# Values' products in two blocks a group, with new merge weights and filling matmuls

## The edit

The last two of the three blocks of products become one, which is issued where the last one was. The products themselves stay the same. Some weights are shifted between neighbouring ticks with almost the same sums, which sets a new merge order, and the counts of filling matmuls change: 47 for one sequence by the new `WARM`.

```diff
-    MXU, TU, QUADS = 11, 10, 3
+    MXU, TU, QUADS = 11, 10, 2
...
-    FFN_W = [3.5, 3.82, 3] + [1.38] * 8 + [1.49, 0.49, 2.49, 1.38, 1.38, 0.65, 1.38, 1.1, 1.38, 1.79, 3.19, 2.08]
+    FFN_W = [3.5, 3.82, 3, 1.38, 1.38, 0.59, 2.17] + [1.38] * 4 + [1.49, 0.49, 2.49, 1.38, 1.38, 0.65, 1.38, 1.1, 1.38, 1.79, 1.64, 3.63]
...
-    MOE_W = [3.96, 3.1, 3.78, 4.13, 3.24, 2.99, 0.83, 1.3, 1.77] + [1.3] * 4 + [0.47, 2.13] + [1.3] * 6 + [0.8, 1.3, 0.55, 2.55] + [1.3] * 5 + [0.44, 2.16, 1.3, 1.3]
-    LINEAR_W = [3.5, 3.82, 2.76, 1.32, 0.73, 1.7, 2.27]
+    MOE_W = [3.96, 3.1, 3.78, 4.13, 3.24, 2.99, 0.83, 1.3, 1.08, 1.07, 2.22, 1.3, 1.3, 0.47, 2.13] + [1.3] * 6 + [0.23, 1.3, 0.38, 1.82, 1.33, 1.47, 1.11, 2.76, 1.3, 0.44, 0.82, 1.3, 2.64]
+    LINEAR_W = [3.5, 3.82, 2.76, 0.63, 1.42, 1.7, 2.27]
...
-    QUAD_END = (4, 6, 10)
+    QUAD_END = (4, 10)
...
-    WARM = dict(ffn=(0, 4, 2), attn0=(2, 0, 0), linear=(4, 3, 1), moe=(0, 0, 0), pre=(1, 2, 0), out=(0,), heads=(1, 0))
+    WARM = dict(ffn=(2, 5, 2), attn0=(1, 1, 0), linear=(2, 6, 1), moe=(0, 1, 0), pre=(1, 3, 0), out=(0,), heads=(1, 3))
```

## The program it belongs to

```python
x = x + 0.5 * L0_ffn(layernorm(x))          # 8 experts, the best 2 count
x = x + L0_attn(layernorm(x))               # one causal head of 128
x = x + 0.5 * L0_ffn(layernorm(x))
x = x + 0.5 * L1_ffn(layernorm(x))          # _attention, then _moe of 4 experts
x = x + L1_attn(layernorm(x))               # linear attention, no softmax
x = x + 0.5 * L1_ffn(layernorm(x))

def _attention(x, wq, wk, wv, wo):          # q, k with rotary angles
    ...
    scores = jnp.einsum('bhqd,bhkd->bhqk', q, k) / jnp.sqrt(jnp.float32(HEAD_DIM))
    causal = jnp.tril(jnp.ones((S, S), dtype=bool))
    scores = jnp.where(causal, scores, -jnp.inf)
    attn = jax.nn.softmax(scores, axis=-1)
    out = jnp.einsum('bhqk,bhkd->bhqd', attn, v)
    return out.transpose(0, 2, 1, 3).reshape(B, S, D) @ wo
```

## Where the time went without the edit

| what | before |
|---|---|
| time, median of 3 | 3803.87 us (3802.83 to 3807.02) |
| profiled execution's own time, its span | 3806.99 us, 3805.1 us |
| granted TensorE clock, mean over the span | 0.959 |
| PE busy | 3319.7 us (87%) |
| DVE busy | 2606.3 us (68%) |
| ACT busy, POOL busy | 1670.3 us, 1268.6 us |
| chain that ended last | PE 61%, DVE 21%, issue 8%, POOL 4%, ACT 4% |
| filling matmuls of one sequence, by `WARM` | 30 |

### Profiler output for the unedited kernel

The page is one execution under the profiler, slowest core; times in us unless marked ns, Lnnn a source line. Parts: engine busy times, 40 slices in busy tenths (PEclk is TensorE's granted clock), DMA queues, the critical chain, the costliest instruction groups (busy, mean ns, idle before and its releaser), DMA issues.

```text
span 3805.1 us, 72572 instructions
## 1 busy us (share of the span) xinstructions
PE 3319.7 (87%) x21293; PEld 1989.2 (52%) x21508; DVE 2606.3 (68%) x7331; ACT 1670.3 (44%) x3059; POOL 1268.6 (33%) x2337
## 2 busy tenths in 40 slices
PE   6788898889898998989989899897988979889897
PEld 4454555455554555545555455554555545555454
DVE  4676766757677576775767757777667675677764
ACT  2436344354443543445435444354443444434534
POOL 4224332343223432234322343233422334233333
PEclk8899999999999999999999999999999999999998
DMA  2110100101101011020110201101001010010110
GB/s 58 23 24 21 23 7 21 42 2 24 27 2 43 2 24 26 2 43 2 24 26 3 43 1 24 26 7 38 6 19 27 19 26 12 13 23 20 21 23 4
DMA packets 62097, 78.06 MB, mean 21 GB/s; under 512 B 8264, under 2 KB 55888, under 8 KB 60048
## 3 DMA queue, kind: packets, MB, share of 16 engines
q1 hardware_dynamic: 59760, 71.55, 8.8%
q10 hardware_dynamic: 1920, 1.57, 0.1%
HBM read 9.13 MB, written 4.19 MB: 4 GB/s over the span
## 4 chain that ended last, share of the span: by engine, by line
PE 61%; DVE 21%; issue 8%; POOL 4%; ACT 4%; DMA 1%; ACTq 1%; DVEq 1%; POOLq 0%; SPq 0%
PE bank L739 8%; PE bank L835 7%; PE bank L733 7%; DVE nmax L1401 6%; PE bank L751 6%; PE bank L821 5%; PE bank L619 5%; PE bank L629 5%; PE bank L783 3%; PE bank L577 3%; DVE stats L1156 2%; PE bank L784 2%; DVE work L1342 1%; POOL roots L1058 1%; ACT work L988 1%
## 5 line engine op out<-in xcount | busy, mean ns | idle before, releaser
L1401 DVE TENSOR_REDUCE nmax<-bank 128x1 f32<-128x512 f32 (+3 forms) x1408 | 841.5, 636 | 242.3 <-PE bank L784 228.7
L988 ACT ACTIVATE work<-bank 128x512 f32<-128x512 f32 x1280 | 727.1, 601 | 491.1 <-PE bank L821 363.1
L1124 POOL TENSOR_SCALAR_AFFINE_SELECT work<-work 128x256 f32<-128x256 f32 (+1 forms) x1280 | 468.9, 370 | 1032.5 <-ACT work L988 1018.9
L1089 POOL TENSOR_TENSOR work<-work 128x512 f32<-128x512 f32 x384 | 513.3, 1340 | 673.3 <-DVE work L1342 528.1
L821 PE MATMUL bank<-Qs,Ks 128*128 128x256 bf16 (+3 forms) x1928 | 429.6, 300 | 97.9 <-DVE nmax L1401 85.5
L1342 DVE SCALAR_TENSOR_TENSOR work<-work,bank 128x512 f32<-128x512 f32 x384 | 262.7, 684 | 320.9 <-PE bank L739 302.0
L751 PEld LDWEIGHTS bank<-w,work 128*128 128x128 f32 x3072 | 391.3, 191 | 152.4 <-issue 126.8
L783 PE MATMUL bank<-Ks,Qs 128*128 128x128 bf16 (+2 forms) x1536 | 389.5, 287 | 89.4 <-DVE nmax L1401 62.6
L733 PE MATMUL bank<-xT,w 128*128 128x512 f32 x768 | 414.6, 622 | 17.8 <-ACT work L947 14.8
L944 ACT ACTIVATE work<-bank 128x512 f32<-128x512 f32 x384 | 228.4, 595 | 448.2 <-PE bank L733 447.7
L739 PE MATMUL bank<-xT,w 128*128 128x512 f32 x768 | 405.3, 610 | 22.2 <-DVE work L1342 22.1
(11 more groups left out here) (161 smaller groups left out, 4134.6 us busy)
## 6 DMA issues: line engine op xcount, KB each, us to landing
Qs<-Qs SPq DMA_DIRECT2D x64, 288.0 KB
Qs<-q_part SPq DMA_DIRECT2D x96, 128.0 KB
Ks<-k_part SPq DMA_DIRECT2D x288, 32.0 KB
Kd<-Ks SPq DMA_DIRECT2D x32, 216.0 KB
Qs<-Qs SPq DMA_DIRECT2D x64, 96.0 KB
Xin<-in_x SPq DMA_DIRECT2D x16, 256.0 KB, 5.5
out_x<-X SPq DMA_DIRECT2D x16, 256.0 KB, 2.3
w<-in_w SPq DMA_DIRECT2D x3, 768.0 KB, 6.2
```

The source lines that it names most:

```text
L988: A(E[s][:, m % RING, :], bank[:, ring_bank(("t", (g, u)), s), :], ACT.Exp, scale=float(HD) ** -0.5).then_inc(e_ready[s].sem, 1)
L1089: G.tensor_tensor(gT[s][:, u % GR, :], upT[s][:, u % 2, :], h1T[s][:, u % 2, :], ALU.mult)\
L1124: G.affine_select(out=v, in_=v, compare_op=ALU.is_ge, fill=0.0, base=0, pattern=pat, channel_multiplier=-1).then_inc(e_masked[s].sem, 1)
L1401: V_.tensor_reduce(nmax[s][:, g % 2, heads[0]:heads[0] + c, t], src, AX_X, ALU.max, negate=True).then_inc(mx_used[s].sem, 1)
```

## Forecast, written ahead of the run

PE, busy 87% of the span, was taken to bound the kernel. 3804 - 19 (blocks) + 20 (fillers) - 30 (clock) = 3775 us, range 3735 to 3815 us.

## Timing with the edit

Slower: a run takes 0.71% more time than it did.

| what | before | after |
|---|---|---|
| time, median | 3805.4 us | 3834.1 us |
| ratio to before, 95% interval | | 1.0071 (1.0053 to 1.0088) |
| granted clock, mean | 0.959 | 0.962 |
| PE busy | 3319.7 us | 3334.3 us |
| ACT's wait for products before it copies the sums (L993) | 65.0 us | 100.2 us |

The kernel became slower by 29 us, 0.7%. (In both profiles a per cent of the matmul records is missing, 21293 and 21541 of 21508 and 21780, so the two busy times of PE are rough.)

A forecast was written before the change was run, and what follows sets the result against it.

The forecast's parts named there:

- 128 times 0.15 us, 19 us, nearly all on PE's path: Joined blocks: one turn through narrow tiles saved per 4 groups, 2 attentions, 16 sequences, 0.15 us each, 19 us gained.
- The wait for the mask: PE before the merged block: the last block waited for this mask already, so its 31.2 us should hardly grow.
- the net gain of 10 us: 272 more fillers, mostly ahead of waits: net cost 20 us, against 30 us back from a higher granted clock.
- The rival outcome: Fillers cost their full 58 us, clock returns 10, blocks 19: about 3833 us; slower by over 0.2% had chance 0.14.
- The weights: New weights shift a few ticks; waits for row maxima can move 10 us either way; counted as nothing.

## Review

### Why the prediction was wrong

The prediction said 3775 us, 29 us faster; the kernel takes 3834 us, 29 us slower, ratio 1.0071 (1.0053 to 1.0088).

**The main cause.** Joining the last two of three blocks of products loses the time. Alone, with the old weights and fillers, it makes the kernel slower, 3825.8 us, ratio 1.0051 (1.0032 to 1.0071). The whole change with three blocks takes 3810.8 us, 1.0006 (0.9994 to 1.0018). The middle block, 0.57 us of work that was ready early, had filled waits of PE in a few groups; joined, it stands behind the waits of the last block, and where PE then has too little work the clock falls under it. With the two joined blocks alone and the middle block put back in three of the 16 groups of each of the eight turns of its loop (24 of 128 groups; one turn works on two sequences), the kernel took 3811.2 us, 1.0001 (0.9990 to 1.0013): the loss was gone. Put back in one group of each turn (8 of 128), it took 3817.7 us, 1.0031 (1.0018 to 1.0044).

**The step that failed: "128 times 0.15 us, 19 us, nearly all on PE's path".** The size of one turn into and out of the narrow tiles was right: eight matmuls over 256 columns held PE 0.57 us, and the joined block takes 1.43 us where the last one took 1.01, so 0.57 of work became 0.42. That saves 0.15 us only where both places are on the path. Where PE was waiting at the old place, nothing is saved and 0.42 us is added. The end of an attention shows it: PE waits 1.84 us for POOL's mask instead of 1.17 us, and then the block takes 0.42 us more. The stretch became 0.86 us longer for its two groups, and with the middle block back it was as long as before.

**The wait for the mask: right in the number by luck.** It was said that PE's wait for the mask, 31.2 us before, would hardly grow, and it is 30.7 us after. But joining the blocks alone made it 38.9 us, and in the whole change the joined blocks took it from 23.0 to 30.7 us: the blocks add some 7.7 us, where the middle block no longer fills the wait, and the new weights and fillers take about as much away. The total also doesn't say how much work stands behind the wait. ACT's wait for the finished products shows that, 65.0 us before and 100.2 us after: 64 copies that wait for a block some 0.5 us longer. That row doesn't give the price either: it was still 85.7 us in a kernel that had lost nothing.

**A fall of the clock was not foreseen.** Where one stream begins its expert layer, PE is thinly used, and without the middle block the granted clock fell just under the longest block. With two blocks alone PE was busy 1.57 and 1.83 us of two stretches of 3 us (before 2.22 and 1.73 us), and the clock in the next 3 us was 0.53. One block of 24 matmuls in each of the eight turns took 2.54 us on average instead of 1.50, 8 us in all. In the kernel after, the same block of one turn took 2.72 us to the next start at a clock of 0.50. The whole stretch around it is 19.1 us longer over the eight turns; with the middle block put back there it is 5.3 us longer, and with three filling matmuls in its place 8.8 us. How much of this the kernel's time keeps is less sure. The kernel before has a fall a few us later, under the experts' first matmuls, in three of the eight turns, and two blocks alone in one, so the fall has partly moved. Over whole runs the mean granted clock doesn't tell the kernels apart either, 0.956 to 0.958 with two blocks alone and 0.954 to 0.958 with three groups put back. That there are two levels and that PE's own recent work decides between them is also in the Trainium skill, "TensorE: Matmul & The Clock Gate", section "What's actually happening"; this case's windows agree, with 1.00 and 0.50. By the Trainium skill, same page, section "HAM oscillation — how this bites in real kernels", half of a stretch at the lower level is lost; here a block of 2.72 us loses 1.29 us against its 1.43 us, which agrees.

**The fillers: the net gain of 10 us did not come.** The prediction charged 20 us for 272 more fillers and credited 30 us for the clock. Alone they raised the mean clock from 0.959 to 0.964 and left the time at 3806.1 us, ratio 1.0002 (0.9988 to 1.0015). Whether cost and gain cancel or both are near nothing is not shown, as no run has one without the other. The rival outcome, that they cost their full 58 us and little comes back, named nearly the right time, 3833 us, for the wrong reason: it counted the blocks as a gain of 19 us.

**The weights** were counted as nothing, and alone they gave 3810.7 us, ratio 1.0002 (0.9986 to 1.0017).

**What stays open.** With the middle block back in 24 groups, 104 turns into and out of the narrow tiles are still saved, by 0.15 us each 16 us, and no gain is seen. ACT's copies in that trace show stretches of two groups that are 0.24 and 0.11 us shorter than before, and one, beside the start of the expert layer, that is still 0.43 to 0.76 us longer; that these cancel was not tested by a run. How much of the 8 us under the long blocks is due to the clock alone is open too: with three filling matmuls in place of the middle block the kernel took 3821.2 us, 1.0038 (1.0025 to 1.0051), which is not told apart from the 3825.8 us with two blocks alone, nor from the 3817.7 us with the middle block back in that one group. Whether ACT being held by the longer block delays anything of its own was not tried apart; with the middle block back in three of the 16 groups of a turn ACT's copies still wait 85.7 us for the products (65.0 us before, 101.9 us with two blocks alone), though the loss is gone, which speaks against it as the main cause. Whether the weights add to the loss of the blocks (1.0073 with them, 1.0051 without) is within the intervals.

### What to carry to other kernels

Before joining small blocks of work to save their fixed cost, look in the timeline at what the engine does at each old place: a block that is ready early and fills a wait is free there, and costs most of its length (0.42 of 0.57 us here) once it stands behind the wait that ends last. Ask of a wait not only whether it grows but how much work is now behind it. And where a stretch is thinly used already, the work taken out of it can be what kept the clock up, so the next long block pays for it. A wait whose total stayed the same under a change of several parts may have been moved both ways; change one part alone before trusting it.

### What the runs showed of the hardware

With two blocks alone the clock fell to the lower level although PE's longest wait in the 6 us before was 1.55 us; PE had been busy 1.57 and 1.83 us of those two stretches of 3 us. Three filling matmuls (0.65 us to the next start) kept it up under the next block of 24, 1.44 us instead of 2.71. In five of the eight turns it was then at the lower level, in whole or in part, under the experts' first two matmuls some 6 us later, up to 1.87 us to the next start instead of 0.96; in the kernel before that is so in three of the eight turns. Going into and out of the narrow tiles costs about 0.15 us a block at the full clock: 16 matmuls over 384 and 128 columns take 1.01 us, and 24 with 256 columns more take 1.43 us, while eight over 256 columns alone take 0.57 us.
